# Layers 2 and 3 attention: ScalarE copies the turned maxima, one turn goes ahead of the output projection, token peaks ahead of the maxima at the border of the layers

### Which function is being tuned?

```python
def cross_attention(x, ctx, Wq, Wkv, Wout, bout):   # 32 heads of 8, 128 queries, 128 keys
    q = rope(x_normed @ Wq)
    k, v = split(ctx @ Wkv)
    k = rope(k)
    w = jax.nn.softmax(q @ k.T * scale, axis=-1)    # for each head
    return (w @ v).reshape(b, n, 256) @ Wout + bout

def per_token_quant_int8(x, eps=1e-7):              # layer 2's feed-forward
    absmax = jnp.max(jnp.abs(x), axis=-1, keepdims=True)
    scale = jnp.maximum(absmax, eps) / 127.0
    q = jnp.clip(jnp.round(x / scale), -128, 127).astype(jnp.int8)
    return (q, scale)
```

### What does the change do?

In layers 2 and 3 the copy of the turned maxima goes from VectorE's list to ScalarE's: behind the exponentials of unit m stands the copy for m + 1, and behind that the emptying of the output bank of m - 1. In unit 5 TensorE turns unit 6's maxima ahead of the output projection; layer 3's first value projection moves from unit 5 to unit 6 on TensorE and ScalarE. The first normalised rows (`dve_8b_apply`) are now made behind the maxima of unit 7 and no longer ahead of them. The token peak of the quantisation is split off as `dve_8b_peak`; for row 1 it stands ahead of the maxima of unit 8. Layer 1 keeps its order.

```diff
--- before.py
+++ after.py
@@ -1573,6 +1573,12 @@
             wait(dve, s_e, m - 1)
             nc.vector.tensor_copy(mb[m % 2][:], psT[:, 0:P]).then_inc(s_mb, 1)
 
+        def act_MB(act, m):
+
+            wait(act, s_mt, m + 1)
+            wait(act, s_e, m - 1)
+            nc.scalar.copy(mb[m % 2][:], psT[:, 0:P]).then_inc(s_mb, 1)
+
         def act_X(act, m):
 
             wait(act, s_e, m + 1)
@@ -1696,18 +1702,15 @@
             b = items[j][1]
             ln[b].dve_apply(dve, b, s_xt, j + 1, 0)
 
-        def dve_8b(dve, j):
-
-            dve_8b_scale(dve, j)
-            dve_8b_round(dve, j)
-
-        def dve_8b_scale(dve, j):
-
-            v = nc.vector
+        def dve_8b_peak(dve, j):
+
             b = items[j][1]
             dve.wait_ge(ln[b].s_xn, 1)
-            xn = ln[b].xn
-            link(dve, v.tensor_reduce(am[:, 0:1], xn[:], AX.X, ALU.max, apply_absolute_value=True))
+            link(dve, nc.vector.tensor_reduce(am[:, 0:1], ln[b].xn[:], AX.X, ALU.max, apply_absolute_value=True))
+
+        def dve_8b_scale(dve, j):
+
+            v = nc.vector
             link(dve, v.tensor_scalar(am[:, 1:2], am[:, 0:1], 1e-7, 1.0 / 127.0, ALU.max, ALU.mult))
             link(dve, v.reciprocal(am[:, 2:3], am[:, 1:2]))
 
@@ -1849,6 +1852,7 @@
                     if i == NI - 1 and s == 1:
                         pe_TO(pe, i - 1)
                     if not L1 and m == 5:
+                        pe_TM(pe, 6)
                         pe_Y(pe, 0)
                     if not L1 and m == 14:
                         pe_Y(pe, 2)
@@ -1857,7 +1861,7 @@
                             pe_K(pe, 2)
                         if m == 4:
                             pe_TK(pe, 2)
-                        if m == 5:
+                        if m == 6:
                             pe_V(pe, 2)
                         if m in (7, 8):
                             pe_8b(pe, m - 7)
@@ -1865,7 +1869,7 @@
                             pe_Q(pe, 3)
                         if m == 10:
                             pe_TQ(pe, 3)
-                    if ahead(m + 1):
+                    if ahead(m + 1) and m != 5:
                         pe_TM(pe, m + 1)
                     if m < M - 2 or m == M - 1:
                         pe_turn_back(pe, m - 1)
@@ -1950,7 +1954,6 @@
                 dve_Q(dve, 0)
                 dve_QL(dve, 0)
                 dve_M(dve, 0)
-                dve_MB(dve, 0)
                 for m in range(M):
                     i, s = divmod(m, SP)
                     if not L1:
@@ -1959,8 +1962,6 @@
                         if m == 2:
                             dve_QL(dve, 1)
                     if not L1:
-                        if m == 6:
-                            dve_8b_apply(dve, 0)
                         if m == 8:
                             dve_8b_scale(dve, 1)
                             dve_8b_round(dve, 1)
@@ -1973,13 +1974,13 @@
                             dve_Y(dve, 0)
                             dve_8a(dve, 0)
                         if m == 6:
+                            dve_8b_apply(dve, 0)
+                            dve_8b_peak(dve, 0)
                             dve_8b_scale(dve, 0)
                         if m == 8:
                             dve_8c(dve, 1)
                         if m == 10:
                             dve_QL(dve, 3)
-                    if ahead(m + 1):
-                        dve_MB(dve, m + 1)
                     if not L1 and m == 14:
                         dve_Y(dve, 2)
                     for j in ring_pieces(m - 1):
@@ -2001,8 +2002,8 @@
                             dve_QL(dve, 2)
                             dve_KL(dve, 3)
                             dve_8b_apply(dve, 1)
+                            dve_8b_peak(dve, 1)
                             dve_M(dve, 8)
-                            dve_MB(dve, 8)
                         if m == 8:
                             dve_stats(dve, 3)
                         if m == 9:
@@ -2118,6 +2119,7 @@
                     act_O(act, 1)
                     return
                 act_Q(act, 0)
+                act_MB(act, 0)
                 for m in range(M):
                     i, s = divmod(m, SP)
                     first = not L1 and i > 0 and s == 0 and ahead(m)
@@ -2132,6 +2134,8 @@
                         act_8(act, 1)
                     if not L1 and m == 5:
                         act_O(act, 0)
+                    if ahead(m + 1):
+                        act_MB(act, m + 1)
                     if m > 0 and s > 0:
                         act_OT(act, m - 1)
                     if i == NI - 1 and s == 1:
@@ -2156,6 +2160,7 @@
                             act_V(act, 3)
                             act_Q(act, 2)
                             act_K(act, 3)
+                            act_MB(act, 8)
                         if m == 10:
                             act_Q(act, 3)
                     for j in ring_pieces(m):
```

More of the change, by code:

```diff
@@ L1697, in dve_8b_apply @@
             ln[b].dve_apply(dve, b, s_xt, j + 1, 0)
-        def dve_8b(dve, j):
-            dve_8b_scale(dve, j)
-            dve_8b_round(dve, j)
+        def dve_8b_peak(dve, j):
+            b = items[j][1]
+            dve.wait_ge(ln[b].s_xn, 1)
+            link(dve, nc.vector.tensor_reduce(am[:, 0:1], ln[b].xn[:], AX.X, ALU.max, apply_absolute_value=True))
         def dve_8b_scale(dve, j):
             v = nc.vector
-            b = items[j][1]
-            dve.wait_ge(ln[b].s_xn, 1)
-            xn = ln[b].xn
-            link(dve, v.tensor_reduce(am[:, 0:1], xn[:], AX.X, ALU.max, apply_absolute_value=True))
             link(dve, v.tensor_scalar(am[:, 1:2], am[:, 0:1], 1e-7, 1.0 / 127.0, ALU.max, ALU.mult))
```

### Where does the old version spend its time?

How to read it: one execution, slowest core, us unless ns; L and a number is a source line. 1 busy time by engine, 2 the same in 40 slices (tenths; PEclk the granted TensorE clock), 3 DMA queues, 4 the chain that set the end, 5 groups by cost and what they waited for, 6 DMA issues and landing times. The chain is left out here.

```text
span 328.7 us, 7049 instructions; the slowest of 8 cores (326.0 to 328.7 us)
## 1 busy us (share of the span) xinstructions
PE 300.8 (91%) x2415; PEld 242.6 (74%) x2431; DVE 236.0 (72%) x536; ACT 179.7 (55%) x436; POOL 178.4 (54%) x186
## 2 busy tenths in 40 slices
PE   6898999999999988889999999889989899899993
PEld 2467889988689756748999997456664566499993
DVE  3558777764579697676579773576678767489995
ACT  1557877774456577726676753146432355275640
POOL 1099916090274599821243895979535650116881
PEclk9799999999999999999999999999999999999999
DMA  7668621647000085009344100740000000253000
GB/s 175 237 218 236 151 67 26 263 97 201 0 3 0 1 237 212 3 3 304 159 146 144 51 1 2 241 193 2 2 1 2 2 0 2 81 210 98 0 2 32
DMA packets 12380, 31.25 MB, mean 95 GB/s; under 512 B 4149, under 2 KB 7993, under 8 KB 10426
## 3 DMA queue, kind: packets, MB, share of 16 engines
q1 hardware_dynamic: 12058, 29.37, 28.0%
q0 software_dynamic: 288, 1.44, 1.4%
HBM read 30.54 MB, written 0.26 MB: 94 GB/s over the span
## 5 line engine op out<-in xcount | busy, mean ns | idle before, releaser
L129 DVE TENSOR_TENSOR moe_wl<-moe_raw,moe_wh 128x768 fp32r<-128x768 f32 x35 | 34.6, 992 | 3.6 <-ACT moe_wh L121 3.6
L121 ACT CAST moe_wh<-moe_raw 128x768 fp32r<-128x768 f32 x45 | 37.2, 833 | 0.0
L1580 ACT ACTIVATE L_pT<-L_psE 128x1024 f32<-128x1024 f32 x20 | 20.5, 1023 | 25.5 <-PE L_psE L1544 25.5
L3204 POOL TENSOR_TENSOR L1moe_hl<-L1moe_hf,L1moe_hh 128x256 fp32r<-128x256 f32 x22 | 20.0, 921 | 25.1 <-ACT L1moe_hh L3244 22.5
L1559 DVE TENSOR_REDUCE L_mxp<-L_psS 128x8 f32<-128x1024 f32 (+2 forms) x24 | 24.7, 1042 | 7.7 <-PE L_psS L1530 7.5
L544 POOL TENSOR_TENSOR moe_wl<-moe_raw,moe_wh 128x1024 fp32r<-128x1024 f32 x9 | 21.5, 2387 | 10.8 <-ACT moe_wh L534 10.2
L129 POOL TENSOR_TENSOR moe_wl<-moe_raw,moe_wh 128x768 fp32r<-128x768 f32 x12 | 22.6, 1886 | 2.5 <-DVE L3moe_hl L2489 2.2
L534 POOL CAST moe_wh<-moe_raw 128x1024 fp32r<-128x1024 f32 x9 | 11.6, 1293 | 17.9 <-PE l_psY L701 17.9
L3043 PE MATMUL L1moe_psGU<-L1in_xh,moe_wh 128*128 128x256 f32 x88 | 18.2, 288 | 0.8 <-issue 0.6
L3129 DVE TENSOR_TENSOR L1moe_hf<-L1moe_sg,L1moe_psGU 128x256 f32<-128x256 f32 x22 | 9.1, 420 | 11.9 <-PE L1moe_psGU L3043 7.3
L3043 PE MATMUL L1moe_psGU<-L1in_xh,moe_wl 128*128 128x256 f32 x88 | 17.6, 281 | 0.0
(11 more groups left out here) (502 smaller groups left out, 1045.7 us busy)
## 6 DMA issues: line engine op xcount, KB each, us to landing
moe_raw<-in_L_pack SPq DMA_DIRECT2D x14, 1152.0 KB, 8.7
moe_raw<-in_L_attn SPq DMA_DIRECT2D x12, 512.0 KB, 7.1
moe_raw<-in_L_pack SPq DMA_DIRECT2D x2, 768.0 KB, 5.1
L1moe_spread<-in_c_gate_spread POOLq DMA_DIRECT2D x1, 1152.0 KB, 11.6
moe_raw<-in_L_pack SPq DMA_DIRECT2D x1, 384.0 KB, 3.3
x<-in_x SPq DMA_DIRECT2D x1, 256.0 KB, 3.3
w_L1q<-in_L_xattn_Wq SPq DMA_DIRECT2D x1, 256.0 KB
w_L1d<-in_L_xattn_Wkv_dca SPq DMA_DIRECT2D x1, 256.0 KB
```

The costliest lines, as they stand in the source:

```text
L121: copy(self.c.wh[:, s], self.c.raw[:, s]).then_inc(self.s_hi, 1)
L129: ops.tensor_tensor(self.c.wl[:, s], self.c.raw[:, s], self.c.wh[:, s].bitcast(F32), ALU.subtract).then_inc(self.s_lo, 1)
L1580: nc.scalar.activation(pT[m % 2][:], psE[:], ACT.Exp, scale=SCALE).then_inc(s_ex, 1)
L3204: nc.gpsimd.tensor_tensor(hl[u % SETS][:], hf[u % HF][:], hh[u % SETS][:].bitcast(F32), ALU.subtract).then_inc(s_hl, 1)
```

### What were the times without the change?

| what | value |
|---|---|
| time, median of 3 runs | 329.27 us (329.06 to 330.49) |
| profiled execution | 330.51 us |
| its span, slowest core | 328.7 us (326.0 to 328.7) |
| busy: TensorE, VectorE, ScalarE, GpSimd | 300.8, 236.0, 179.7, 178.4 us |
| granted TensorE clock, 195 to 275 us | 1.00 in each 10 us |
| TensorE busy, 195 to 275 us | 72.61 of 80 us |
| copy of the maxima, VectorE, L1574 | 20 times (4 in layer 1), median 291 ns |
| maxima, VectorE, L1559 | 1,219 ns each |
| copy of the output bank, ScalarE, L1603 | about 0.26 us each |

### What happened to the run time?

Change in run time: +0.63%.

The changed kernel takes 331.69 us in the median (331.06 to 332.24) against 329.25 us; the ratio is 1.0063 with a 95% interval of 1.0043 to 1.0083. It is slower by 2.1 us by the ratio and 2.4 by the medians, where 328.7 us was forecast. Of the executions behind the later sections one each of the kernel before, of the kernel with fillers and of the one with a single copy moved took 353 to 357 us, with the cores of one die at a mean granted clock of 0.83 to 0.92; the ratios leave these three out, and they shift no median by more than 0.06 us.

The account below looks back on a forecast made before the run. TensorE, busy about nine tenths of every slice, was taken to set the pace, so only its idle stretches counted. Terms of -0.85, -0.25, -0.2 and +0.9 gave -0.4 us; with 0.2 for small shifts, 328.7 us, within 327.7 to 330.1.

Parts of the forecast that it names:

- The output projection behind the next turn: Unit 5: TensorE's 0.44 us wait before the output projection is filled by unit 6's turn; part of a 0.85 us gain.
- Unit 1's maxima sooner: Unit 1: its maxima come 0.25 us sooner, counted as a gain.
- The output bank emptied too late in units 3 and 11: Units 3 and 11: TensorE must wait for both copies before writing the bank, 0.45 us each, 0.9 us lost.
- Units 8 to 11: Units 9 to 11: 1.3 us won shrinks to about 0.2 because the last queries' copy stands behind unit 11's turn.
- The border of the layers: Between layers 2 and 3: the 0.85 us gain was counted as carried over it.
- The sum, -0.4 us: Attention of layers 2 and 3: gains of 0.85, 0.25 and 0.2 us against a loss of 0.9 us.
- small shifts: No place named: a further 0.2 us allowed beside the sum to reach 328.7 us.
- the low part of the last queries behind unit 11's turn: Unit 10: it comes half a microsecond after unit 11's turn, and the next scores need it.
- The prediction's slower case: Unit 11's turn no sooner, last queries 1.1 us late, GpSimd's masks behind them, both output banks late: 331.0 us.

### Why was the prediction wrong?

The forecast was 328.7 us, within 327.7 to 330.1, and 331.69 us was measured against 329.25. The cause of the loss is the clock of TensorE. In unit 10 the new copy of unit 11's maxima was put on ScalarE ahead of the copy of the last item's queries. It waits for TensorE's turn, so the queries come late and TensorE is idle for 1.13 us ahead of the scores of units 11 and 12. The granted clock then falls from full (2.4 GHz) to half (1.2 GHz) on some of the eight cores, four in the profiled execution; the worst takes 65.37 us from the first to the last turn of the attentions against 61.48 us for a core that keeps its clock. With five filler matmuls in that stretch and the wait unchanged, the kernel took 328.83 us in place of 331.69. With the queries copied ahead of unit 11's maxima, and the stretch gone, it took 327.96.

Point by point:

- **The output projection behind the next turn, counted at 0.85 us.** Right. From the turn of unit 5 to that of unit 7 it was 7.77 us before and 6.94 after.
- **Unit 1's maxima sooner by 0.25 us.** Right in kind, too small: from the turn of unit 1 to that of unit 2, 3.80 us became 3.37, a gain of 0.43.
- **The output bank emptied too late in units 3 and 11, 0.9 us.** Right: 0.5 us each (3.26 to 3.77 and 3.29 to 3.76). With the bank emptied first in these two units, both went (0.49 and 0.48 us).
- **Units 8 to 11: 1.3 us won on VectorE, all but 0.2 lost again because the last queries come behind the turn.** Right in length. The turns of units 8 to 11 lie 1.35 us closer together, and the step from 11 to 12 is 1.2 us longer (2.75 to 3.95).
- **The border of the layers.** It was taken as unchanged and costs 0.15 us (13.13 to 13.28), not looked into further.
- **The sum, -0.4 us.** Met on every core that keeps its clock (61.89 to 61.48 us), and wrong for the chip. That it was met so closely is partly luck: unit 1 gave 0.18 us more than was counted and the border took 0.15 that was not. The further 0.2 us put down for small shifts did not show in these lengths.

The step that failed is the one from these lengths to the time. The forecast held that only TensorE's few idle stretches could be won or lost, and so weighed an idle microsecond as a microsecond; the granted clock, 1.00 in the kernel before, had no term in it. That term, put at nothing without a reason, measured 2.9 us. The forecast named the right wait, the low part of the last queries behind unit 11's turn, and wrote it off against the gain ahead of it. Before, TensorE's idle time in units 9 to 11 lay in pieces of 0.46, 0.57 and 0.39 us, all ahead of the turn of unit 11; the change took two of them away and put one of 1.13 us behind that turn. In length the trade is nearly even, and in idle time too: 1.42 us before, 1.52 after. What differs is where the idleness lies: all of it now stands close around the turn of unit 11. That the idleness of the new stretch brings the fall is shown by the fillers; whether its length in one piece decides, or its nearness to the 0.39 us ahead of the turn, was not tried. And it needs no other part of the change: in the kernel before, with only this one of the sixteen copies moved, the clock fell on four cores of eight and the time was 332.67 us.

The prediction's slower case, 331.0 us, is close to the time measured and yet not what happened, so its nearness is luck: it had the turn of unit 11 come no sooner, the last queries 1.1 us late and both banks late. The turn did come sooner, and no core at full clock is slower than before.

That a wait on ScalarE holds up what stands behind it fits what the Trainium skill says in "TensorE: Matmul & The Clock Gate", section "Architectural detail: the array is 16× 32×32, not 1× 128×128": ScalarE and VectorE take their instructions strictly in order. The trace agrees: the queries were ready at 257.3 us and copied at 258.82. The same page of the Trainium skill, section "A second HAM failure mode: psum-queue depth-cycling", tells of a kernel whose short but frequent idle times between groups of matmuls made the clock go down and up. The runs here agree that idle times of this size can do it: adding one of 1.13 us was followed by one fall, on some cores only, and not by a repeated one.

### What carries over to other kernels?

When an operation moves to another engine, list what stands behind it there and ask what it waits for. A copy that waits for TensorE is best kept behind a copy that TensorE waits for: here moving one such entry of ScalarE's list back took the changed kernel from 331.69 to 327.96 us. Where a sum of gains and losses is near nought on an engine that is nine tenths busy, look at where the idle time lies and not only at how much there is; a stretch that can't be avoided can be filled, which cost nothing here and won 2.9 us. On eight cores the worst one sets the time, so a fall of the clock that hits some cores is paid by the whole chip: in all six timed executions of the changed kernel the slowest core had a mean clock of 0.982 to 0.984, as the worst hit core of the profiled one has.

### What did the runs show of the hardware that was not expected?

- One idle stretch of 1.13 us was followed by a fall of the granted clock on 4, 4 and 2 of eight cores in the three profiles that had it (the changed kernel, the kernel before with one copy moved, the changed kernel with the bank emptied first), and by no fall in the three that did not. TensorE was busy for 9.06 of the 10 us from 245 to 255 us and for 9.83 from 265 to 275 us, read on core 4 of the changed kernel.
- The cores that were hit and those that were not ran the same instructions with the same wait to within 0.01 us on cores 3 and 4. They had entered the attentions up to 3 us apart. Why one is hit and another not was not tried and stays open.
- The fall cost 1.2 us on three cores and 3.9 us on one. The long one was still at a granted clock of 0.50 from 265 to 270 us, behind the 0.40 us wait for the output bank at 264.04. Whether that second wait drew it out is open: the three cores with the short loss had the same 0.40 us wait and were back at 1.00 from 265 us on, and with the bank emptied first one core still lost 2.9 us (63.42 against 60.5).
- The kernel before had a fall too, elsewhere: two of its eight cores had a granted clock of 0.79 from 8 to 16 us and reached the attentions 2.6 us late (first turn at 213.3 us, the others at 210.6 to 211.2). That explains their span of 328.7 us against 326.0 to 326.5.
